# A six-stage transformer kernel: its first attention's queries sent to DRAM in two parts, its setup trimmed, its output stored by quarters

## The chip, the cores and the metric

The kernel runs on one core of one Trainium2 chip, as one launch. The metric is the device time of that launch in microseconds (us). Three timed runs of the kernel before gave 3337.78, 3337.82 and 3339.60, a median of 3337.82. Its profile comes from one further execution.

## What is computed

Two layers over 32 batches of 64 tokens of 128 features, with a second input of 32 x 1601 x 128 (the context). Each step reads `x` and adds to it:

```
x = x + _L0_xattn_ref(_layernorm(x), ctx_1024, ctx_1024, mask, Wq, bq, Wk, bk, Wv, bv, Wo, bo)   # 16 heads of 8
x = x + _L0_attn_ref(_layernorm(x), ...)        # delta rule, chunked
x = x + _L0_ffn_ref(_layernorm(x), ...)         # 8 experts, top 2
x = x + _L1_xattn_ref(ctx_1024, _layernorm(x), ...)   # 8 heads of 64
x = x + _L1_attn_ref(_layernorm(x), ...)        # gated delta rule
x = x + _L1_ffn_ref(_layernorm(x), ...)         # attention over batches, 8 experts, top 2
return x
```

The first line is the stage that the change touches most:

```
qh = (q @ Wq.T + bq).reshape(Bsz, Sq, H, D).transpose(0, 2, 1, 3)
kh = (k @ Wk.T + bk).reshape(Bsz, Skv, H, D).transpose(0, 2, 1, 3)
attn = jnp.einsum('bhqd,bhkd->bhqk', qh, kh) * scale
attn = jax.nn.softmax(jnp.where(safe[:, None, None, :], attn, -jnp.inf), axis=-1)
out = jnp.einsum('bhqk,bhkd->bhqd', attn, vh)
return out.transpose(0, 2, 1, 3).reshape(Bsz, Sq, E) @ Wo.T + bo
```

## The kernel before, in words

A chain of stages works on `k.x`, the tokens in SBUF as 16 tiles of 128 x 128: setup, first cross attention (`stage_xattn0`), delta rule, experts, second cross attention, second delta rule, a last stage of attention and experts (`stage_ffn1`), and `stage_store`. In each stage the five engines have an instruction stream of their own, written out by hand, and meet only at semaphores; a stage ends when all engines have ended theirs. All DMAs are issued by SP, in the order of its stream.

**Setup** (L125 to L183) loads `x`, the mask, the four weights of the first attention and its biases (`boB` is the output bias, the last of eight loads counted on `ld_w0`). VectorE (DVE) turns the mask into a row of additive bias for each batch (L145, L147); SP waits for the weights, for `x` and for that bias, and writes the rows to DRAM (L138). GpSimd (POOL) makes constants; `negdiag` (128 x 1024) takes four of its instructions: two memsets and two affine selects.

**The first cross attention** runs a loop over 32 batches, software-pipelined: step b computes the probabilities and products of batch b, the row maxima of batch b+1, the keys and values of batch b+2, and turns the context of batch b+3. Before the loop stands a head, in this order on TensorE (PE): turn the context of batch 0, transpose the normalised `x` (`norm_tensor`), keys of batch 0, all queries, values of batch 0, batch 1 whole, turn batch 2, then the maxima (`tops(0, ...)`) of batch 0. In step 0 PE turns batch 3 at its sixth tile.

The normalisation goes over three engines: DVE's statistics, POOL's power (`norm_pool`, L217), then DVE's sixteen `tensor_scalar` (L210).

Scores are computed in bfloat16 with queries and keys in three parts each (a value, its remainder, the remainder's remainder). The pieces cross DRAM, so that SBUF gets them in another order. On SP's queue:

- `load(b, a)`: the context of batch b to SBUF, 768 KB and a rest (L344, L346).
- `spill(b, a, g)`: six stores of key pieces of columns 0 to 1024 (g = 0) or the other 577 (g = 1) to `KD` (L356).
- `stack(b, a, g)`: a row of the mask's bias (L362), then eight loads `KD` to `KS`, each of 96 partitions read as six pieces of 16 rows (L366), after a wait for the six spills.
- three stores of the query pieces `Q1`, `Q2`, `Q3` to `QD` (L391), each after DVE has made it. DVE makes them of all 2048 columns in four steps (L660 to L666), after all four of ScalarE's query evictions.
- `spread(lo, hi, sem)`: six loads `QD` to `QP` for a range of batches, 16 partitions each (L371).

The head's order on SP: load 0, load 1, bias rows, load 2, spill (0), the three query stores, stack (0, 0, 0), stack (0, 0, 1), spread of batches 0 to 7, spill and stack (1, 1, 0), spill and stack (1, 1, 1), spread of batches 8 to 31, load 3, and then step by step load b+4, spill and stack b+2.

`expand` (L591) makes the query operand of a batch from `QP`; the first waits for the first spread. The query pieces share the buffers `PT` of the probabilities.

**The last stage** ends with eight experts over four quarters of the tokens (`Moe`); DVE adds each expert's product into `k.x` (L1410, semaphore `ax`, 32 counts a quarter). `stage_store` then writes `k.x` to `out` with four DMAs, one for each group of 32 partitions, and waits for them.

Of the kernel before, what the change touches and what calls it, by code (L numbers as in the profile page):

```python
# [89 lines left out]
def stage_setup(k, s):  # L90
# [34 lines left out]
    with nc.Block() as block:  # L125
        @block.sync
        def _(sp):
# [22 lines left out]
        def _(pool):  # L150
            k.begin(pool)
            for t, v in ((k.ident, 0.0), (k.ones, 1.0), (k.onesb, 1.0), (k.half, -0.5), (k.heads, 1.0), (k.subhead, 1.0)):
                pool.memset(t[:, :], v).then_inc(made, 1)
            pool.memset(k.negdiag[:, :, :], 0.0).then_inc(made, 1)
            pool.wait_ge(made, 7)
            pool.affine_select(out=k.ident[:, :], in_=k.ident[:, :], compare_op=ALU.not_equal, fill=1.0, base=0,
                               pattern=[[-1, P]], channel_multiplier=1).then_inc(made, 1)
            pool.affine_select(out=k.negdiag[:, :, :], in_=k.negdiag[:, :, :], compare_op=ALU.not_equal, fill=-1.0,
                               base=-97, pattern=[[-1, 8], [0, P]], channel_multiplier=1).then_inc(made, 1)

            pool.affine_select(out=k.heads[:, :], in_=k.heads[:, :], compare_op=ALU.is_ge, fill=0.0, base=0,
                               pattern=[[-8, 16]], channel_multiplier=1).then_inc(made, 1)
# [20 lines left out]
            pool.wait_ge(made, 22)  # L183
# [57 lines left out]
def stage_xattn0(k, s):  # L241
# [41 lines left out]
    NU = 26  # L283
    PTILE = 10
# [53 lines left out]
    with nc.Block() as block:  # L338
        @block.sync
        def _(sp):  # L340
# [26 lines left out]

            def spread(lo, hi, sem):
# [30 lines left out]
            spread(8 * T, B * T, s["ldq1"])  # L399
# [10 lines left out]
        def _(pool):  # L410
# [10 lines left out]
            norm_pool(k, pool, s["n"])  # L421

# [47 lines left out]
        def _(act):  # L470
# [100 lines left out]
        def _(v):  # L571
# [105 lines left out]
            v.wait_ge(s["pz"], 6)  # L677
            topped(0, 0)
# [8 lines left out]
            step(31, 1, False, False)  # L687
            v.tensor_tensor(k.x[:, :, :], k.x[:, :, :], k.boB[:, :].unsqueeze(1).to_broadcast([P, NT, D]), ALU.add).then_inc(s["x"], 1)
# [194 lines left out]
def xattn0_sems(k):  # L883
    s = {n: k.sem("a0_" + n) for n in ("ld0", "ld1", "ldq0", "ldq1", "qw", "kw0", "kw1", "mz", "q3", "qe0", "w", "wc", "q", "qc", "pz", "kz", "cmade", "y", "x")}
# [2043 lines left out]
```

## Time and profile before

| | before |
|---|---|
| median of three timed runs | 3337.82 us |
| the profiled execution, its own time | 3342.74 us |
| its span | 3340.9 us |
| mean granted TensorE clock | 0.947 |
| PE busy | 3005.6 us (90%) |
| DVE, ScalarE, POOL busy | 2094.8, 1513.2, 1965.1 us |
| DMA moved | 232.46 MB, 70 GB/s on average |

The page cuts the span into 40 slices of 83.5 us; each digit is a tenth of the slice:

```profile
PE   4799999999999779998899999999999778888788
```

"DVE" is VectorE, "ACT" ScalarE, "POOL" GpSimd, "SPq" the queue of SyncE, which only issues DMAs; its time is that of issuing. In the timelines consecutive instructions of one line are merged into one row with a count, whose duration runs from the first's start to the last's end. A DMA share of 1.00 is all 16 DMA engines busy.

### The profile page before, as it was taken

The numbers are of one execution on the slowest core, as the hardware profiler recorded it, in microseconds if no ns is written. First come the engines' busy times: TensorE is split into PE (matmuls) and PEld (weight loads), VectorE is DVE, ScalarE is ACT, GpSimd is POOL, SyncE is SP. The second block draws the span as 40 slices with busy tenths as digits, with TensorE's granted clock in tenths as the row PEclk, the third lists the DMA queues.
The fourth block names the chain that finished last, engine by engine and source line by source line (L and its number), as shares of the span: only waits on it lengthen the run. The fifth ranks groups of instructions, "written<-read, shape, count | busy, mean of one in ns | idle before, by whom it ended". The sixth has DMA issues, their size and how long they took to land. (4 is left out here: it accounts for less than half of the span.)

```text
span 3340.9 us, 61822 instructions
## 1 busy us (share of the span) xinstructions
PE 3005.6 (90%) x19853; PEld 1784.6 (53%) x19900; DVE 2094.8 (63%) x4572; ACT 1513.2 (45%) x2411; POOL 1965.1 (59%) x1260
## 2 busy tenths in 40 slices
PE   4799999999999779998899999999999778888788
PEld 2355555555555667764444444444444357777456
DVE  4577777777777552126767776777675366666652
ACT  2466666666666313325344444444444231112633
POOL 4478778778778320004788888888888425433500
PEclk8799999999999789998999999999999888888789
DMA  6755555555553010001000000000000000000300
GB/s 169 178 174 185 195 175 184 193 177 183 193 179 111 3 42 9 0 15 41 20 30 20 29 20 29 20 29 20 29 20 10 8 1 0 0 0 1 79 1 13
DMA packets 147586, 232.46 MB, mean 70 GB/s; under 512 B 16548, under 2 KB 85228, under 8 KB 147501
## 3 DMA queue, kind: packets, MB, share of 16 engines
q1 hardware_dynamic: 147500, 231.36, 21.7%
q8 instruction: 49, 0.80, 0.1%
q14 instruction: 37, 0.30, 0.0%
HBM read 147.80 MB, written 83.52 MB: 69 GB/s over the span
## 5 line engine op out<-in xcount | busy, mean ns | idle before, releaser
L438 POOL TENSOR_TENSOR sb_a_acc<-sb_a_acc,sb_a_PT 128x1024 f32<-128x1024 f32 x252 | 596.7, 2368 | 38.0 <-ACT sb_a_PT L516 31.7
L599 DVE TENSOR_REDUCE sb_a_mx<-ps_a_A 128x1 f32<-128x512 f32 x768 | 506.3, 686 | 97.3 <-PE ps_a_A L759 92.2
L516 ACT ACTIVATE sb_a_PT<-ps_a_SC 128x1024 f32<-128x1024 f32 (+1 forms) x416 | 425.7, 1023 | 309.3 <-PE ps_a_SC L782 280.6
L1674 POOL TENSOR_TENSOR sb_a_acc<-sb_a_acc,sb_a_PT 128x512 f32<-128x512 f32 (+2 forms) x384 | 487.5, 1270 | 37.2 <-ACT sb_a_PT L1770 10.5
L1770 ACT ACTIVATE sb_a_PT<-ps_a_SC 128x1024 f32<-128x1024 f32 (+2 forms) x256 | 234.3, 916 | 564.3 <-PE ps_a_SC L2049 330.7
L2068 PE MATMUL ps_a_PV<-sb_a_PT,sb_a_XN 128*128 128x512 f32 (+2 forms) x896 | 435.6, 603 | 2.2 <-ACT sb_a_PT L1770 0.7
L1863 DVE TENSOR_REDUCE sb_a_mx<-ps_a_A 128x1 f32<-128x512 f32 x384 | 256.6, 679 | 280.3 <-PE ps_a_A L2024 240.1
L2049 PE MATMUL ps_a_SC<-sb_a_QX,sb_a_XT 128*128 128x512 f32 (+1 forms) x832 | 396.7, 596 | 0.1
L759 PE MATMUL ps_a_A<-sb_a_KS,sb_a_QS 97*128 97x512 bf16 x768 | 301.2, 393 | 24.1 <-DVE sb_a_QS L591 18.3
L782 PE MATMUL ps_a_SC<-sb_a_QS,sb_a_KS 105*128 105x128 bf16 (+1 forms) x3328 | 256.8, 220 | 13.4 <-DVE sb_a_QS L613 13.4
L793 PE MATMUL ps_a_PV<-sb_a_PT,sb_a_V 128*32 128x256 f32 (+1 forms) x3328 | 266.7, 392 | 0.4 <-issue 0.3
L782 PEld LDWEIGHTS ps_a_SC<-sb_a_QS,sb_a_KS 105*128 105x128 bf16 (+1 forms) x3328 | 217.4, 99 | 83.5 <-ACT sb_a_PT L516 23.2
L2049 PEld LDWEIGHTS ps_a_SC<-sb_a_QX,sb_a_XT 128*128 128x128 f32 (+1 forms) x832 | 152.2, 186 | 202.9 <-issue 200.4
L2068 PEld LDWEIGHTS ps_a_PV<-sb_a_PT,sb_a_XN 128*128 128x128 f32 (+2 forms) x896 | 163.8, 191 | 131.4 <-issue 117.3
L217 POOL TENSOR_TENSOR sb_rstd<-sb_rstd,sb_half 128x16 f32<-128x16 f32 x8 | 23.2, 2905 | 319.2 <-DVE sb_rstd L203 256.2
L982 POOL TENSOR_TENSOR sb_a4c_LT<-sb_a4c_E,sb_LV 128x512 f32<-128x512 f32 x48 | 66.6, 1393 | 240.8 <-DVE sb_a4c_QL L1011 179.0
L438 POOL TENSOR_TENSOR sb_a_acc<-sb_a_PT 128x1024 f32<-128x1024 f32 x32 | 75.4, 2358 | 212.0 <-ACT sb_a_PT L516 212.0
L1634 POOL TENSOR_TENSOR sb_a_XN<-sb_a_C,sb_a_gm 128x1536 f32<-128x1536 f32 x64 | 123.5, 1952 | 94.7 <-PE ps_a_PV L2068 94.0
L1857 DVE TENSOR_SCALAR sb_a_C<-sb_a_C,sb_a_cag,sb_a_crs 128x128 f32<-128x128 f32 (+1 forms) x416 | 170.1, 480 | 0.0
L759 PEld LDWEIGHTS ps_a_A<-sb_a_KS,sb_a_QS 97*128 97x128 bf16 x768 | 74.5, 97 | 175.4 <-DVE sb_a_mx L599 107.5
L1031 DVE TENSOR_TENSOR sb_a4c_XX<-sb_a4c_XX,ps_a4c_PP 128x1024 f32<-128x1024 f32 (+1 forms) x80 | 89.1, 1114 | 113.4 <-PE ps_a4c_PP L967 113.4
L937 ACT ACTIVATE sb_a4c_T1s<-ps_a4c_T 128x512 f32<-128x512 f32 x80 | 47.8, 597 | 244.4 <-PE ps_a4c_T L958 244.4
(530 smaller groups left out, 5902.3 us busy)
## 6 DMA issues: line engine op xcount, KB each, us to landing
sb_a_C<-in_ctx_dram SPq DMA_DIRECT2D x64, 768.0 KB
a_KD<-sb_a_K SPq DMA_DIRECT2D x192, 256.0 KB, 4.1
sb_a_KS<-a_KD SPq DMA_DIRECT2D x256, 192.0 KB
a_KD<-sb_a_K SPq DMA_DIRECT2D x192, 144.2 KB, 2.6
sb_a_KS<-a_KD SPq DMA_DIRECT2D x256, 108.2 KB
sb_a_QP<-a_QD SPq DMA_DIRECT2D x6, 384.0 KB, 16.4
sb_a_dn<-n_L_ffn_expert_down_dram SPq DMA_DIRECT2D x1, 2048.0 KB, 15.1
a_QD<-sb_a_PT SPq DMA_DIRECT2D x3, 512.0 KB, 3.0
```

Of the source, the lines that this page charges most:

```text
L438: pool.tensor_tensor(acc[:, :], first[:, :], PT[slot(a, j)][:, :], ALU.add).then_inc(s["acc"], 1)
L516: act.activation(PT[slot(a, j)][0:n, :], SC[(a + j) % 2][0:n, :], ACT.Exp).then_inc(s["exp"], 1)
L599: v.tensor_reduce(mx[:, p, c:c + 1], A[u % 2][:, :], AXX, ALU.max).then_inc(s["am"], 1)
L759: mm = pe.matmul(A[u % 2][:, :], QS[a][0:ROWM + 1, p, :], KS[a][0:ROWM + 1, p, 512 * c:512 * c + 512], start=True, stop=True)
L782: mm = pe.matmul(SC[(a + j) % 2][0:m, P * p:P * p + P], KS[a][0:ROWS, p, P * j:P * j + m], QS[a][0:ROWS, p, :], start=True, stop=True)
L793: mm = pe.matmul(PV[32 * g:32 * g + 32, 0, :], V[a][0:m, j, 32 * g:32 * g + 32], PT[slot(a, j)][0:m, G * T * g:G * T * g + G * T], start=( ...
L1674: pool.tensor_tensor(acc[a][0:m, :], first, PT[u % 4][0:m, HQ * i:HQ * i + HQ], ALU.add).then_inc(s["acc"], 1)
L1770: act.activation(PT[u % 4][0:m, 0:n], SC[u % 2][0:m, 0:n], ACT.Exp).then_inc(s["exp"], 1)
L1857: v.tensor_scalar(C[a][0:m, j, :], C[a][0:m, j, :], cag[a][0:m, j, 0:1], crs[a][0:m, j:j + 1], ALU.subtract, ALU.mult)\
L1863: v.tensor_reduce(mx[:, u % 4, u // 4:u // 4 + 1], A[u % 2][:, :], AXX, ALU.max).then_inc(s["am"], 1)
L2049: mm = pe.matmul(o, XT[a][:, col(j):col(j) + m], QX[a][:, :, :], start=True, stop=True)
L2068: mm = pe.matmul(PV[:, :], XN[a][0:m, j, :], PT[u % 4][0:m, HQ * i:HQ * i + HQ], start=(j == 0), stop=(j == NK))
```

## The change

1. In setup the load of `boB` and all four negdiag instructions leave; the store of the mask rows is issued before SP's waits for weights and `x`.
2. `boB` is loaded in the first attention, behind `load(2, 0)`; DVE waits for it only before it adds it at the stage's end. POOL makes `negdiag` there, right behind `norm_pool`, and DVE waits for it before its first use.
3. The queries are split at batch 8 (512 of 2048 columns): DVE makes the pieces of the first part after ScalarE's first eviction, then those of the second. SP stores the first part's pieces, then issues the first half of key stack 0, waits for the stores, issues the first spread, the second half of key stack 0 and the stores of the second part. It waits for those before the second spread, and ScalarE waits for them before it writes its first probabilities into the shared buffer.
4. The output leaves by quarters: SP stores four DMAs of a quarter as soon as the last expert of the quarter is added; of the last quarter SP stores two and ScalarE two. The store stage is gone.

```diff
@@ setup, SP
-            sp.dma_start(k.boB[:, :], d["L0_xattn_bo"].partition_broadcast(P)).then_inc(ld_w0, 16)
-            sp.wait_ge(ld_w0, 16 * 8)
-            sp.wait_ge(ld_x, 16)
             sp.wait_ge(s["bias"], 3)
             sp.dma_start(k.bias_rows, maskF[:, :]).then_inc(s["st_m"], 16)
+            sp.wait_ge(ld_w0, 16 * 7)
+            sp.wait_ge(ld_x, 16)
             sp.wait_ge(s["st_m"], 16)
@@ setup, POOL
-            pool.memset(k.negdiag[:, :, :], 0.0).then_inc(made, 1)
-            pool.wait_ge(made, 7)
+            pool.wait_ge(made, 6)
...
-            pool.affine_select(out=k.negdiag[:, :, :], in_=k.negdiag[:, :, :], compare_op=ALU.not_equal, fill=-1.0,
-                               base=-97, pattern=[[-1, 8], [0, P]], channel_multiplier=1).then_inc(made, 1)
...
-            pool.affine_select(out=k.negdiag[:, :, :], in_=k.negdiag[:, :, :], compare_op=ALU.not_equal, fill=-1.0,
-                               base=0, pattern=[[-1, 8], [0, P]], channel_multiplier=1).then_inc(made, 1)
-            pool.wait_ge(made, 21)
-            pool.memset(k.negdiag[96:97, :, :], 1.0).then_inc(made, 1)
@@ first attention, SP
+    SPANS = ((0, 8 * T), (8 * T, B * T))
+            def pieces(h):
+                lo, hi = SPANS[h]
+                for n, ready in enumerate((1, 3, 4)):
+                    sp.wait_ge(s["q3"], 4 * h + ready)
+                    sp.dma_start(QD[n][:, lo:hi], (Q1, Q2, Q3)[n][:, lo:hi]).then_inc(s["qw"], 16)
...
             load(2, 0)
+            sp.dma_start(k.boB[:, :], d["L0_xattn_bo"].partition_broadcast(P)).then_inc(s["ldb"], 16)
             for g in range(2):
                 spill(0, 0, g)
-            for n, ready in enumerate((1, 3, 4)):
-                sp.wait_ge(s["q3"], ready)
-                sp.dma_start(QD[n], (Q1, Q2, Q3)[n]).then_inc(s["qw"], 16)
-            for g in range(2):
-                stack(0, 0, g)
+            pieces(0)
+            stack(0, 0, 0)
             sp.wait_ge(s["qw"], 48)
-            spread(0, 8 * T, s["ldq0"])
+            spread(*SPANS[0], s["ldq0"])
+            stack(0, 0, 1)
+            pieces(1)
             for g in range(2):
                 spill(1, 1, g)
                 stack(1, 1, g)
-            spread(8 * T, B * T, s["ldq1"])
+            sp.wait_ge(s["qw"], 96)
+            spread(*SPANS[1], s["ldq1"])
             load(3, 1)
@@ first attention, POOL
             norm_pool(k, pool, s["n"])
+            pool.memset(k.negdiag[:, :, :], 0.0).then_inc(s["ng"], 1)
+            for n, base in enumerate((-97, 0)):
+                pool.wait_ge(s["ng"], n + 1)
+                pool.affine_select(out=k.negdiag[:, :, :], in_=k.negdiag[:, :, :], compare_op=ALU.not_equal, fill=-1.0,
+                                   base=base, pattern=[[-1, 8], [0, P]], channel_multiplier=1).then_inc(s["ng"], 1)
+            pool.wait_ge(s["ng"], 3)
+            pool.memset(k.negdiag[96:97, :, :], 1.0).then_inc(s["ng"], 1)
+            pool.wait_ge(s["ng"], 4)
@@ first attention, ScalarE
+            act.wait_ge(s["qw"], 96)
             probs(0, 0, 0)
@@ first attention, DVE
-            v.wait_ge(s["qc"], NT // 4)
-            v.tensor_copy(Q1, QT).then_inc(s["q3"], 1)
...
+            for h, (lo, hi) in enumerate(SPANS):
+                q, q1, q2, q3 = (t[:, lo:hi] for t in (QT, Q1, Q2, Q3))
+                v.wait_ge(s["qc"], (1, NT // 4)[h])
+                v.tensor_copy(q1, q).then_inc(s["q3"], 1)
+                v.wait_ge(s["q3"], 4 * h + 1)
+                v.tensor_tensor(q, q, q1, ALU.subtract).then_inc(s["q3"], 1)
+                v.wait_ge(s["q3"], 4 * h + 2)
+                v.tensor_copy(q2, q).then_inc(s["q3"], 1)
+                v.wait_ge(s["q3"], 4 * h + 3)
+                v.tensor_tensor(q3, q, q2, ALU.subtract).then_inc(s["q3"], 1)
...
             v.wait_ge(s["pz"], 6)
+            v.wait_ge(s["ng"], 4)
             topped(0, 0)
...
+            v.wait_ge(s["ldb"], 16)
             v.tensor_tensor(k.x[:, :, :], k.x[:, :, :], k.boB[:, :].unsqueeze(1).to_broadcast([P, NT, D]), ALU.add).then_inc(s["x"], 1)
@@ last stage, SP
+            for c in range(NT // 4):
+                wait(sp, s["ax"], 4 * E8 * (c + 1))
+                for q in range(Q4 if c < NT // 4 - 1 else Q4 // 2):
+                    sp.dma_start(by_token[q][:, 4 * c:4 * c + 4, :], k.x[B * q:B * q + B, 4 * c:4 * c + 4, :]).then_inc(s["out"], 16)
+            sp.wait_ge(s["out"], 16 * Q4 * (NT // 4))
@@ last stage, ScalarE
             m.scalar(act, s)
+            by_token, c = d["out"].rearrange("b (n q) d -> q b n d", q=Q4), NT // 4 - 1
+            wait(act, s["ax"], 4 * E8 * (c + 1))
+            for q in range(Q4 // 2, Q4):
+                act.dma_start(by_token[q][:, 4 * c:4 * c + 4, :], k.x[B * q:B * q + B, 4 * c:4 * c + 4, :]).then_inc(s["out"], 16)
@@ store stage, and its place in program()
-def stage_store(k, s):
...
-            for q in range(P // B):
-                sp.dma_start(by_token[q], k.x[B * q:B * q + B, :, :]).then_inc(s["stored"], 16)
-            sp.wait_ge(s["stored"], 16 * (P // B))
```

## Rows read from the trace of the kernel before

**Rows 1.** Windows: stretch, each engine's busy time (instructions), granted clock, DMA share, GB/s.

```profile
110.30:130.90 20.60, 0.67 (x10) 0.34 (x6) 1.36 (x2) 1.02 (x1) 7.21 (x5) 0.59 1.04 159
```

**Rows 2.** Timeline: start, us, engine, line, operation, [idle before <- releaser]; DVE and PE.

```profile
72.92 1.14 DVE L591 TENSOR_SCALAR sb_a_QS<-sb_a_QP,sb_a_half 96x512 bf16<-96x512 bf16 x4 [24.91 <-DMA sb_a_QP<-a_QD]
...
130.90 1.11 PE L720 MATMUL ps_a_M<-sb_ident,sb_a_C 128*128 128x128 f32 x4 [19.93 <-DMA sb_a_CR<-in_ctx_dram]
```

**Rows 3.** Timeline of the SP queue (DMA issues), 30 to 133 us.

```profile
30.67 7.20 SPq L356 DMA_DIRECT2D a_KD<-sb_a_K  x12
38.03 6.24 SPq L391 DMA_DIRECT2D a_QD<-sb_a_PT  x3
...
45.14 5.90 SPq L366 DMA_DIRECT2D sb_a_KS<-a_KD  x8
...
58.53 3.54 SPq L371 DMA_DIRECT2D sb_a_QP<-a_QD  x6
...
76.86 6.29 SPq L366 DMA_DIRECT2D sb_a_KS<-a_KD  x8
...
104.07 28.90 SPq L356 DMA_DIRECT2D a_KD<-sb_a_K  x12
```

**Rows 4.** Timeline of the setup stage: POOL, DVE and the SP queue.

```profile
2.83 1.09 POOL L158 TENSOR_SCALAR_AFFINE_SELECT sb_negdiag<-sb_negdiag 128x1024 bf16<-128x1024 bf16 x1
...
6.98 0.40 DVE L147 TENSOR_SCALAR sb_su_maskF<-sb_su_maskI 32x65 bf16<-32x65 int32 x1
...
10.55 0.95 POOL L182 MEMSET sb_negdiag<- 1x1024 bf16 x1
11.13 0.39 SPq L138 DMA_DIRECT2D out_dram<-sb_su_maskF  x1
13.37 0.36 SPq L344 DMA_DIRECT2D sb_a_C<-in_ctx_dram  x1
```

**Rows 5.** Waits of the SP queue: waiting line <- releaser: total us, times, longest.

```profile
SPq L2878 <- DMA out_dram<-sb_x: 3.2, 1, 3.2
SPq L138 <- DMA sb_boB<-in_L_xattn_bo_dram: 3.0, 1, 3.0
```

**Rows 6.** Timeline from the first normalisation to the split of the queries: POOL, DVE.

```profile
19.84 2.92 POOL L217 TENSOR_TENSOR sb_rstd<-sb_rstd,sb_half 128x16 f32<-128x16 f32 x1
22.80 4.19 DVE L210 TENSOR_SCALAR sb_hn<-sb_x,sb_mv,sb_rstd 128x128 f32<-128x128 f32 x16 [4.01 <-POOL sb_rstd L217]
...
32.30 3.65 POOL L427 TENSOR_TENSOR sb_a_K<-sb_a_RK,sb_a_K 128x512 bf16<-128x512 f32 x4 [9.54 <-ACT sb_a_K L494]
...
36.78 1.23 DVE L660 CAST sb_a_PT<-sb_hn 128x2048 bf16<-128x2048 f32 x1 [4.30 <-ACT sb_hn L543]
```

**Rows 7.** Timelines of POOL and DVE in two later stages, 1577 and 2644 us.

```profile
1577.07 11.03 POOL L1674 TENSOR_TENSOR sb_a_acc<-sb_a_acc,sb_a_PT 128x512 f32<-128x512 f32 x8
...
1578.84 10.11 DVE L1857 TENSOR_SCALAR sb_a_C<-sb_a_C,sb_a_cag,sb_a_crs 128x128 f32<-128x128 f32 x13
...
2643.83 7.42 DVE L210 TENSOR_SCALAR sb_hn<-sb_x,sb_mv,sb_rstd 128x128 f32<-128x128 f32 x16 [3.02 <-POOL sb_rstd L217]
...
2644.01 3.51 POOL L2212 MEMSET sb_a_KP<- 128x4096 f32 x1
```

**Rows 8.** Windows: a query store, a key stack, a spread (the last two values: DMA).

```profile
38.70:39.80 1.10, 0.38 (x4) 0.19 (x3) 1.10 (x1) 0.56 (x3) 0.00 (x0) 1.00 1.02 397
47.20:57.20 10.00, 4.77 (x33) 3.76 (x33) 0.81 (x2) 4.77 (x11) 8.81 (x17) 0.94 0.38 144
61.00:66.00 5.00, 0.00 (x0) 0.00 (x0) 0.00 (x0) 0.00 (x0) 2.59 (x10) 0.50 1.13 123
```

**Rows 9.** Timeline of the end.

```profile
3331.49 1.13 DVE L1410 SCALAR_TENSOR_TENSOR sb_x<-ps_a5m_D,sb_a5m_comb,sb_x 128x128 f32 x4 [0.66 <-PE ps_a5m_D L1378]
3332.89 3.58 SPq L2883 DMA_DIRECT2D out_dram<-sb_x  x4
```

**Rows 10.** The page's DMA issues: tensors, count, KB each, median us to landing.

```profile
a_KD<-sb_a_K SPq DMA_DIRECT2D x192, 144.2 KB, 2.6
```

More of the change, by code:

```diff
@@ L153, in _ @@
                 pool.memset(t[:, :], v).then_inc(made, 1)
-            pool.memset(k.negdiag[:, :, :], 0.0).then_inc(made, 1)
-            pool.wait_ge(made, 7)
+            pool.wait_ge(made, 6)
             pool.affine_select(out=k.ident[:, :], in_=k.ident[:, :], compare_op=ALU.not_equal, fill=1.0, base=0,
                                pattern=[[-1, P]], channel_multiplier=1).then_inc(made, 1)
-            pool.affine_select(out=k.negdiag[:, :, :], in_=k.negdiag[:, :, :], compare_op=ALU.not_equal, fill=-1.0,
-                               base=-97, pattern=[[-1, 8], [0, P]], channel_multiplier=1).then_inc(made, 1)
             pool.affine_select(out=k.heads[:, :], in_=k.heads[:, :], compare_op=ALU.is_ge, fill=0.0, base=0,
                                pattern=[[-8, 16]], channel_multiplier=1).then_inc(made, 1)
-            pool.wait_ge(made, 10)
+            pool.wait_ge(made, 8)
             pool.affine_select(out=k.heads[:, :], in_=k.heads[:, :], compare_op=ALU.is_ge, fill=0.0, base=7,
                                pattern=[[8, 16]], channel_multiplier=-1).then_inc(made, 1)
-            pool.wait_ge(made, 11)
+            pool.wait_ge(made, 9)
             pool.tensor_tensor(k.subhead[:, :], k.heads[:, 0:4], k.heads[:, 4:8], ALU.add).then_inc(made, 1)
             for g in (2, 3):
-                pool.wait_ge(made, 10 + g)
+                pool.wait_ge(made, 8 + g)
                 pool.tensor_tensor(k.subhead[:, :], k.subhead[:, :], k.heads[:, 4 * g:4 * g + 4], ALU.add).then_inc(made, 1)
@@ L175, in _ @@
             for g in range(4):
-                pool.wait_ge(made, 16 + g)
+                pool.wait_ge(made, 14 + g)
                 pool.memset(k.quad[32 * g:32 * g + 32, g:g + 1], 1.0).then_inc(made, 1)
-            pool.wait_ge(made, 20)
-            pool.affine_select(out=k.negdiag[:, :, :], in_=k.negdiag[:, :, :], compare_op=ALU.not_equal, fill=-1.0,
-                               base=0, pattern=[[-1, 8], [0, P]], channel_multiplier=1).then_inc(made, 1)
-            pool.wait_ge(made, 21)
-            pool.memset(k.negdiag[96:97, :, :], 1.0).then_inc(made, 1)
-            pool.wait_ge(made, 22)
+            pool.wait_ge(made, 18)
     ctx.close()
@@ L883, in xattn0_sems @@
 def xattn0_sems(k):
-    s = {n: k.sem("a0_" + n) for n in ("ld0", "ld1", "ldq0", "ldq1", "qw", "kw0", "kw1", "mz", "q3", "qe0", "w", "wc", "q", "qc", "pz", "kz", "cmade", "y", "x")}
+    s = {n: k.sem("a0_" + n) for n in ("ld0", "ld1", "ldq0", "ldq1", "qw", "ldb", "ng", "kw0", "kw1", "mz", "q3", "qe0", "w", "wc", "q", "qc", "pz", "kz", "cmade", "y", "x")}
     s.update({f"kd{a}{p}": k.sem(f"a0_kd{a}{p}") for a in range(2) for p in range(2)})
@@ L2554, in ffn1_sems @@
 def ffn1_sems(k):
-    s = {n: k.sem("a5_" + n) for n in ROUTE_SEMS + ("st", "sth", "ldx", "ldh", "ldw", "lde", "cm", "cb", "wt", "wc", "wk", "q", "qc", "v", "vc", "vz", "xh")}
+    s = {n: k.sem("a5_" + n) for n in ROUTE_SEMS + ("st", "sth", "ldx", "ldh", "ldw", "lde", "cm", "cb", "out", "wt", "wc", "wk", "q", "qc", "v", "vc", "vz", "xh")}
     for n in MOE_SEMS + ("kp", "ka", "sc", "dx", "ds", "ex", "su", "rc", "pt", "pv", "r2", "nr", "zt", "zc", "pr", "hx"):
@@ L2868, in stage_ffn1 @@
     ctx.close()
-def store_sems(k):
-    return {"stored": k.sem("stored")}
-def stage_store(k, s):
-    nc = k.nc
-    with nc.Block() as block:
-        @block.sync
-        def _(sp):
-            by_token = k.dram["out"].rearrange("b (n q) d -> q b n d", q=P // B)
-            for q in range(P // B):
-                sp.dma_start(by_token[q], k.x[B * q:B * q + B, :, :]).then_inc(s["stored"], 16)
-            sp.wait_ge(s["stored"], 16 * (P // B))
 def program(nc, dram):
     stages = [(setup_sems, stage_setup), (xattn0_sems, stage_xattn0), (delta0_sems, stage_delta0), (moe0_sems, stage_moe0),
-              (xattn1_sems, stage_xattn1), (delta1_sems, stage_delta1), (ffn1_sems, stage_ffn1), (store_sems, stage_store)]
+              (xattn1_sems, stage_xattn1), (delta1_sems, stage_delta1), (ffn1_sems, stage_ffn1)]
     with ExitStack() as ctx:
@@ L2894, in program @@
             k.run(sems, body)
-        nc.clear_and_free_semaphores(k.done + k.stage)
+        nc.clear_and_free_semaphores(k.stage)
 INPUTS = [
```

6 lines of the change are left out of this document (removed).

## The prediction

> **What bounds the kernel now.** I read the page first: its slices show PE (TensorE) short of full work near the start, at full work up to about 1100 us, and an empty end. The windows by stage say what the worst of it is worth: from 110.30 to 130.90 us PE works 0.67 of 20.6 us [rows 1]. The change touches only the first 150 us and the last 8, so what lies between is taken as a block that moves with whatever starts it.
>
> The timeline of the start shows what starts it. PE waits twice. The first wait ends when the spread queries land: VectorE (DVE) idles 24.91 us until 72.92 for QP, and PE's first maxima follow [rows 2]. The second ends when the context of batch 3 lands: PE's transposes at 130.90 had waited 19.93 us for it [rows 2]. The second comes later, so moving the first pays nothing unless the second moves too. Batch 3 is loaded by `load(3, 1)`, the last of the head's work on the SP queue, behind both halves of the key stacks of two batches and both spreads. What counts is how much sooner **the SP queue and the DMA engines behind it** get through that list, whose issues the timeline of SP shows [rows 3], not how much sooner batch 0 can start.
>
> **The change part by part.** The sums are made against the profiled execution, 3342.74 us with a span of 3340.9. The median of the three timed runs is 3337.82, 4.92 lower; I take the differences from the profile and put them on the median.
>
> *Setup.* SP issues the mask store at 11.13, after a wait of 3.0 us for boB, and the next stage's first load follows at 13.37, 2.24 later [rows 4, 5]. With boB gone and the store ahead of the waits, it needs only the bias, which DVE ends at 6.98 + 0.40 = 7.38: issued near 7.45, it ends the stage at 9.7 if it lands as fast, 3.7 sooner. It now shares the engines with the tail of the weights, so I take 3.5; bounds 2.5 and 3.7. GpSimd (POOL) does not decide: it ended at 10.55 + 0.95 = 11.5 and loses four negdiag instructions, 0.95 + 1.09 + 1.09 + 0.95 = 4.08 us [rows 4]. The boB load goes behind `load(2, 0)`, where SP idles until 30.67; nothing.
>
> *negdiag moved.* Its four instructions now follow the power L217 on POOL, which ends at 19.84 + 2.92 = 22.76. POOL's next work stands at 32.30, so on POOL's own queue they are free. But the same power releases DVE's sixteen L210, 4.19 us from 22.80 [rows 6], and behind them stand PE's transposes, then in PE's order the keys of batch 0, then the spills at 30.67. The trace has this very meeting later: at 2643.83 the same sixteen L210 took 7.42 us, 3.23 longer, beside a POOL memset of 3.51 us that started 0.18 after them [rows 7]. Nor does DVE keep POOL out once it runs: the thirteen L1857 of the same shape at 1578.84 took 10.11 us beside POOL's L1674 [rows 7]; at L210's pace, 4.19 / 16 = 0.26 each, they are 3.4 us. So 6.7 us went in the 9.26 us until POOL's row ended (1577.07 + 11.03 = 1588.10), 0.72 of the meeting; the first case gives 3.23 of 3.69, 0.88. For 4.08 us that is 2.9 to 3.6. I take **3.4 us lost**, near the second, which has the same DVE instructions and a memset. Bounds: 0.95, if DVE keeps the port after the first memset, and 4.1, if it gets nothing done in between. This gives back the whole of the setup.
>
> The Trainium skill speaks against this move: "SBUF — State Buffer", section "Who interferes with whom", says that a DVE copy, cast or tensor_scalar in a two-port mode and a GpSimd instruction block each other for a whole instruction, and whichever issues first goes first. The trace agrees, since the memset of 3.51 us held L210. By that rule alone the loss is at most the 4.08, and the sum would be 0.7 us less of a gain.
>
> *Queries in two parts.* SP stood in three QD stores from 38.03 for 6.24 us, waiting for DVE, whose first of four steps took 1.23 us for 2048 columns and began at 36.78 [rows 3, 6]. Four steps of a quarter need about 1.8 us (from 36.78 to the 44.27 of the last store are 7.5) and no longer wait for the other three quarters of ScalarE. Even if POOL's pieces from 32.30 on hold them up by an instruction of about 1 us they are ready near 37.87, when the spills end (30.67 + 7.20). Three stores at 0.45 or so (the spread's six take 3.54, 0.59 each) put the first stack at 39.4 instead of 44.3: **4.9 us sooner on SP** [rows 3]. Then follow the first half of the stack, the spread at about 46 instead of 58.53, the second half, three stores of the other 384 KB parts, and spill (1, 1, 0).
>
> The spread lands about 12 us sooner, like its issue. That is worth nothing by itself: PE then waits for batch 3 some 10 us longer. For batch 3 the DMA engines count. While a key stack moves, the share of the 16 engines is 0.38 at 144 GB/s [rows 8]: about six are full and ten idle, and each later transfer has a share that queues behind those six. The spread makes all slow (1.13 of the engines at 123 GB/s in 61 to 66 [rows 8]). From the first stack issue at 45.14 until SP was released for stack (1, 1, 0) at 76.86 passed 31.72 us, which hold both stack halves, one spread with its slowing, and a spill [rows 3]. The new order holds the same, and inside it three stores of 384 KB: 1.18 MB at the 397 GB/s of the old ones [rows 8] = 3.0 us. So SP is released 4.9 - 3.0 = 1.9, say **2.0 us sooner**, and from there to `load(3, 1)` all is issued in the old order. Bounds: 5.1, if those stores hide on the ten idle engines, and nothing, if the spread slows the two-kilobyte stack rows more than the short ones that it met before.
>
> The new waits: ScalarE's for 96 on qw stands before its first probabilities, with only the eviction of values (1, 1, 3) and then step 0 behind it, which PE waits for; its stores are issued before spill (1, 1, 0), PE's maxima end some 15 us later, and batch 3 is later still. SP's own for 96 before the second spread, and DVE's for negdiag and boB, are met long before. All cost nothing.
>
> *Output by quarters.* DVE's last instruction ends at 3331.49 + 1.13 = 3332.62; the store stage begins its four issues of 256 KB at 3332.89, which take 3.58, SP waits another 3.2, and 1.2 us of clean-up follow [rows 9, 5]. Now three quarters go out during the experts. The last has four stores of 64 KB, two on SP and two on ScalarE, whose work is done. Two issues at 0.45 start the second at 3333.1; the nearest landing, of 144 KB from SBUF to DRAM, takes 2.6 [rows 10], and I take 2.3, so 3335.4, and with 1.2 the end is at 3336.6: **4.3 us saved**. Bounds 3.3 (ScalarE's issues late by 1) and 5.0. That the earlier quarters slow the experts I price at nothing: these run without transfers, and DMA idles; a slowdown of 0.5 us would be inside the bounds.
>
> Sum: -3.5 + 3.4 - 2.0 - 4.3 = **-6.4 us**: 3331.4 on the median, about 3336.3 in a profiled execution.
>
> **The rivals.** (1) *The port is hardly fought for*: DVE is held by the first memset only, 0.95 instead of 3.4: -8.9, 3329.0. For it speaks that POOL waits on its own semaphore after each of the four; against, that POOL's chained additions at 1577.07 wait so too and still got in. (2) *The queue gives all its lead*: 5.1 instead of 2.0: -9.5, 3328.3. Against: the six engines are full. (3) *The queue gives nothing*: -4.4, 3333.4. For it: the spread now runs beside two-kilobyte rows. (4) *Batch 3 is not the bound* and the start counts in full, 12 us: -3.5 + 3.4 - 12 - 4.3 = -16.4, 3321.4. Against: the 19.93 us. (5) *Slower*: SP is blocked at the head of full rings. At 104.07 twelve spills took 28.90 us, 2.41 each, against 0.60 at 30.67 [rows 3]. If the nine issues of stores and spill that now stand ahead of stack (1, 1, 0) went at that pace while the engines starve, 9 x 1.8 = 16.3 us, the queue would lose 14.3 instead of gaining 2: -3.5 + 3.4 + 14.3 - 4.3 = +9.9, 3347.7. From 8.4 us of blocking on the kernel is slower. Against: SP waited for the landing before 76.86 in any case, so it has slack. (6) That the change doesn't do what it says could only be ScalarE's two stores coming late: the 3.3 above.
>
> **How the numbers follow.** Forecast 0.58 (its own range 3329.5 to 3333.2), rival 1 0.16, rival 2 0.07, rival 3 0.12, rival 4 0.03, rival 5 0.04. The predicted time is the forecast's, 3331.4. The range 3327.8 to 3334.6 leaves out rivals 4 and 5 and the far ends of 1 to 3. A measurement of this kernel can tell about 0.2%, here 6.7 us, so the line for faster lies at 3331.1, just below the forecast: 0.26 of its 0.58 and rivals 1, 2 and 4 make 0.52 faster by more; the rest of the forecast and rival 3 make 0.44 within; slower 0.04.
>
> **What would show it.** Setup: the first context load near 9.9 instead of 13.37. Port: sixteen L210 of 7 to 8 us beside four negdiag rows; at 4.2 to 5.2 rival 1 holds. Queue: the first transfer of stack (1, 1, 0) about 2 us ahead of 76.86; PE's wait for batch 3 near 30 us, ended near 129; if PE does not wait there, rival 4. Tail: from DVE's last end to the span's end near 4.0 instead of 8.3. The prediction is wrong if the stretch from 150 us to the experts' end is anything but a plain shift.

## The result, and the profile after

| kernel | median us | runs | ratio to the kernel before, 95% interval |
|---|---|---|---|
| before | 3339.18 | 18 | |
| changed | 3331.53 | 18 | 0.9977, 0.9970 to 0.9985 |
| changed, a second measurement | 3331.45 | 11 | 0.9980, 0.9971 to 0.9989 (before: 3337.78, 30 runs) |

The change takes off 7.65 us by the first pair of medians and 6.33 by the second; 6.4 were predicted. The profiled execution after has a span of 3330.6 us, against 3340.9.

The timeline of the changed kernel, SP's queue first, then POOL, DVE and PE, each in order of time, answers to [rows 2 to 4], [rows 6] and [rows 9]:

```profile
7.55 0.43 SPq L135 DMA_DIRECT2D out_dram<-sb_su_maskF  x1
10.32 0.35 SPq L335 DMA_DIRECT2D sb_a_C<-in_ctx_dram  x1
31.09 7.28 SPq L347 DMA_DIRECT2D a_KD<-sb_a_K  x12
38.41 1.43 SPq L364 DMA_DIRECT2D a_QD<-sb_a_PT  x3
40.73 5.91 SPq L357 DMA_DIRECT2D sb_a_KS<-a_KD  x8
46.68 2.84 SPq L369 DMA_DIRECT2D sb_a_QP<-a_QD  x6
50.81 10.92 SPq L357 DMA_DIRECT2D sb_a_KS<-a_KD  x8
61.77 1.97 SPq L364 DMA_DIRECT2D a_QD<-sb_a_PT  x3
75.59 4.81 SPq L357 DMA_DIRECT2D sb_a_KS<-a_KD  x6
...
101.26 0.43 SPq L335 DMA_DIRECT2D sb_a_C<-in_ctx_dram  x1
...
3326.98 0.79 SPq L2645 DMA_DIRECT2D out_dram<-sb_x  x2
3326.99 0.88 ACTq L2726 DMA_DIRECT2D out_dram<-sb_x  x2
...
19.65 0.96 POOL L421 MEMSET sb_negdiag<- 128x1024 bf16 x1
20.76 2.38 POOL L424 TENSOR_SCALAR_AFFINE_SELECT sb_negdiag<-sb_negdiag 128x1024 bf16<-128x1024 bf16 x2 [0.15 <-POOL sb_negdiag L421]
23.20 0.95 POOL L427 MEMSET sb_negdiag<- 1x1024 bf16 x1
...
19.74 6.86 DVE L200 TENSOR_SCALAR sb_hn<-sb_x,sb_mv,sb_rstd 128x128 f32<-128x128 f32 x16 [4.01 <-POOL sb_rstd L207]
62.52 1.40 DVE L599 TENSOR_SCALAR sb_a_QS<-sb_a_QP,sb_a_half 96x512 bf16<-96x512 bf16 x4 [14.08 <-DMA sb_a_QP<-a_QD]
3325.83 1.12 DVE L1422 SCALAR_TENSOR_TENSOR sb_x<-ps_a5m_D,sb_a5m_comb,sb_x 128x128 f32 x4 [0.66 <-PE ps_a5m_D L1390]
...
26.93 4.45 PE L743 MATMUL ps_a_SC<-sb_a_CT,sb_w0T 128*128 128x512 f32 x8
127.00 1.11 PE L732 MATMUL ps_a_M<-sb_ident,sb_a_C 128*128 128x128 f32 x4 [26.98 <-DMA sb_a_CR<-in_ctx_dram]
```

Read four places. The setup's end: the first context load at 10.32 instead of 13.37. The port: DVE's sixteen normalisations in 6.86 us, with POOL's four negdiag instructions beside them. The queue: the first stack at 40.73, the first spread landed at 62.52 instead of 72.92, the first transfer of stack (1, 1, 0) at 75.59, and PE still waiting for batch 3, until 127.00. The tail: DVE's last instruction ends at 3325.83 + 1.12 = 3326.95, SP and ScalarE issue two stores each at once, and the span ends 3.65 us later; before it was 8.28.

The windows of the changed kernel around that wait (the fields of [rows 1], the granted clock third from the end) show what the wait is for and what it leaves:

```profile
26.00:28.50 2.50, 2.50 (x7) 1.44 (x7) 0.62 (x4) 1.20 (x2) 0.00 (x0) 1.00 0.12 40
...
100.00:110.00 10.00, 0.02 (x1) 0.00 (x0) 0.75 (x2) 0.86 (x1) 6.50 (x5) 0.58 1.05 119
127.00:132.40 5.40, 5.40 (x28) 3.05 (x28) 2.08 (x3) 1.76 (x3) 0.31 (x1) 0.50 1.06 359
132.40:150.00 17.60, 17.03 (x198) 9.84 (x198) 12.32 (x21) 10.17 (x15) 7.40 (x4) 1.00 0.39 131
```

From 100 us on all sixteen DMA engines are busy at 119 GB/s: this is the spread of batches 8 to 31, ahead of `load(3, 1)`. After it PE runs 5.4 us at a granted clock of 0.50, its 1.2 GHz level, before it is back at 1.00. The first row, with PE in the keys of batch 0, is taken up again under negdiag below.

### The profile page after: what moved, and what is told of

The parts are those of the page before. It is cut to its first block and busy times, and to the rows that moved or that the text cites. A ratio compares the mean times of both kernels' runs of the same rounds, so it can differ in the third digit from the quotient of the medians.

```text
span 3330.6 us, 61832 instructions
## 1 busy us (share of the span) xinstructions
PE 3004.0 (90%) x19853; PEld 1784.0 (54%) x19900; DVE 2098.6 (63%) x4576; ACT 1514.1 (45%) x2411; POOL 1966.0 (59%) x1260
```

## The experiments

**Both kernels once more, unchanged.** For the scatter of one profile. The kernel before has one execution here, 3333.58 us, and only its timeline is used.

> The changed kernel once more, without an edit, for a second profile and for times beside the three kernels below. The stretch from 150 us to the experts' end was no plain shift: against the kernel before, the same instructions stood 3.0 us sooner at 150 to 1064 us, 2.2 at 1240, 4.6 at 1276 to 1497, 5.4 at 1540 to 2030, 7.2 at 2063 to 2394 and 5.6 at the end. Theory A, these steps belong to the one execution that was profiled: in a second profile of the same kernel the instructions of 150 to 3100 us stand up to 2 or 3 us elsewhere against the first profile, with steps at other places, and the time of the wait for batch 3 moves too (it ended at 127.0) by up to 2 us, because the spread of the queries before it takes other times. Theory B, the change works on in later stages: the second profile stands within 0.3 us of the first at every one of these places.

> The kernel before once more, without an edit, for a second profile of its head. If batch 3's landing after its issue (28.6 us in the first profile; 25.7, 27.9, 27.9 and 27.1 in the four of the changed kernel and its kin that keep this order) is chance, it is again between 25.5 and 28.7 here and the wait for batch 3 ends between 127.9 and 131; if the old order itself makes it slower, it is above 28.3.

Rows of the changed kernel's second profile, then of the kernel before's second:

```profile
26.86 4.63 PE L743 MATMUL ps_a_SC<-sb_a_CT,sb_w0T 128*128 128x512 f32 x8
129.41 1.11 PE L732 MATMUL ps_a_M<-sb_ident,sb_a_C 128*128 128x128 f32 x4 [28.90 <-DMA sb_a_CR<-in_ctx_dram]
1107.97 3.19 DVE L187 BATCH_NORM_STATS2 sb_st<-sb_x 128x6 f32<-128x128 f32 x16 [0.54 <-PEq L329]
1496.17 3.19 DVE L187 BATCH_NORM_STATS2 sb_st<-sb_x 128x6 f32<-128x128 f32 x16 [0.63 <-DVEq L1453]
```

```profile
12.83 0.36 SPq L344 DMA_DIRECT2D sb_a_C<-in_ctx_dram  x1
29.32 7.20 SPq L356 DMA_DIRECT2D a_KD<-sb_a_K  x12
75.52 4.81 SPq L366 DMA_DIRECT2D sb_a_KS<-a_KD  x6
26.68 2.91 PE L731 MATMUL ps_a_SC<-sb_a_CT,sb_w0T 128*128 128x512 f32 x8
128.27 1.12 PE L720 MATMUL ps_a_M<-sb_ident,sb_a_C 128*128 128x128 f32 x4 [18.89 <-DMA sb_a_CR<-in_ctx_dram]
```

Theory A. In the first profile of the changed kernel the two DVE rows stand at 1107.18 and 1493.79: the same program was 0.8 us later at the first and 2.4 later at the second. The wait for batch 3 ended at 127.00 and at 129.41, in the kernel before at 130.90 [rows 2] and 128.27. From its issue to PE's first transpose batch 3 took 25.7 and 27.9 us in the changed kernel, 28.6 and 27.3 in the kernel before. So one pair of profiles can't price a term of 2 us at that wait: the first pair gives 3.9, crossing it with the second between -1.1 and 3.9. Terms have to be read between two points near each other, which the following does. The whole head shows the same: at the first row maxima behind 151 us the two profiles of the changed kernel lead those of the kernel before by 3.1, 1.7, 0.6 and -0.8 us in the four pairs, 1.1 on average. Each pair's lead is within 0.1 us of that still at 1000 us, so this scatter arises in the head and stays.

**negdiag out of the port's way.** POOL makes it behind the last `third(1, c)` instead of behind the power:

```diff
@@ first attention, POOL
             norm_pool(k, pool, s["n"])
-            pool.memset(k.negdiag[:, :, :], 0.0).then_inc(s["ng"], 1)
...
             for c in range(4):
                 third(1, c)
+            pool.memset(k.negdiag[:, :, :], 0.0).then_inc(s["ng"], 1)
...
             core_consts(k, pool, s["cmade"])
```

> negdiag's four GpSimd instructions moved behind the last third piece of the second batch, ahead of the constants, where GpSimd has 23 us of room and VectorE waits for the spread; nothing else. Theory 1, VectorE's sixteen normalisations are held by GpSimd at the port they share: they fall from 6.86 to 4.2 us, TensorE's transposes after them have no gaps, and the keys of batch 0 lose the slow second matmul that followed those gaps (their eight matmuls take 3.6 instead of 4.45); the first spill is issued at 27.6 instead of 31.09, 3.5 us sooner, and TensorE's wait for batch 3 ends 3.5 us sooner (123.5). Time 3.5 us below the changed kernel, about 3328. Rival, the sixteen are slow for a reason of their own (new addresses, the boB transfer that now runs beside them): they stay near 6.9 and nothing moves. Rival, the head regains 3.5 us and the queue gives it back, since the DMA engines, not the issues, set batch 3's landing: first spill at 27.6, batch 3 still near 127.

Measured: 3329.36 us (8 runs), 0.9969 (0.9958 to 0.9980); 2.1 us below the changed kernel of the same measurement, with intervals that overlap. Its timeline:

```profile
19.81 4.19 DVE L200 TENSOR_SCALAR sb_hn<-sb_x,sb_mv,sb_rstd 128x128 f32<-128x128 f32 x16 [4.01 <-POOL sb_rstd L207]
26.86 7.18 SPq L347 DMA_DIRECT2D a_KD<-sb_a_K  x12
123.97 1.12 PE L732 MATMUL ps_a_M<-sb_ident,sb_a_C 128*128 128x128 f32 x4 [27.58 <-DMA sb_a_CR<-in_ctx_dram]
```

And PE's weight loads for the keys of batch 0 in the changed kernel, one for each matmul:

```profile
28.64 0.34 PEld L743 LDWEIGHTS ps_a_SC<-sb_a_CT,sb_w0T 128*128 128x128 f32 x1 [0.52 <-issue]
29.49 0.34 PEld L743 LDWEIGHTS ps_a_SC<-sb_a_CT,sb_w0T 128*128 128x128 f32 x1 [0.52 <-issue]
30.18 0.19 PEld L743 LDWEIGHTS ps_a_SC<-sb_a_CT,sb_w0T 128*128 128x128 f32 x1 [0.36 <-issue]
30.61 0.19 PEld L743 LDWEIGHTS ps_a_SC<-sb_a_CT,sb_w0T 128*128 128x128 f32 x1 [0.24 <-issue]
```

The sixteen are back at 4.19 us exactly, the transposes' gaps are gone and the first spill is 4.2 us sooner. Of that 2.67 is the port. The rest is the keys of batch 0, which took 4.45 us in the changed kernel and 2.91 here. Up to about 30 us their matmuls follow each other every 0.85 us, behind it every 0.43; in norm_free it is 0.43 from the start. That is TensorE's clock, at its lower level until then. The 1.00 of the window from 26.00 to 28.50 us is not a reading: the record of the granted clock in the trace has its first entry, to 1.00, at 30.01 us, and where it has no entry the view counts 1.00. In all twelve profiles the keys take 2.91 us and half the time from their start to that first entry (here 26.93 to 30.01, so 1.54 more; in norm_free the entry stands at 24.11, before they start), to 0.01 us.

That second part is not wholly negdiag's: the keys took 3.59 to 4.63 us in the five profiles with negdiag beside the normalisation and 2.91 to 4.13 in the seven without. But from the stage's first load to the clock's rise it is 18.0 to 20.1 us in those five and 13.3 to 16.4 in the seven, more than the 2.7 by which the keys start later. Why it rises later is not shown. From the first load to the first spill it is 19.9 to 21.0 us in the five (mean 20.6) and 16.5 to 17.8 in the seven (mean 16.8): 3.7 us for negdiag at this place, 2.7 for the port and 1.0 for the clock.

**boB back in the setup**, the mask store still early:

```diff
+            sp.dma_start(k.boB[:, :], d["L0_xattn_bo"].partition_broadcast(P)).then_inc(ld_w0, 16)
             sp.wait_ge(s["bias"], 3)
             sp.dma_start(k.bias_rows, maskF[:, :]).then_inc(s["st_m"], 16)
-            sp.wait_ge(ld_w0, 16 * 7)
+            sp.wait_ge(ld_w0, 16 * 8)
...
```

> The changed kernel with the load of boB back in the setup, behind the biases, and SP's wait for it there; the mask store stays ahead of the waits. Theory 1, boB's landing and the store share the end: boB lands near 11 as before (its wait ended at 11.13), so the next stage's first load is issued at 11.3 to 11.6 instead of 10.32; moving boB is worth 1.0 to 1.3 us, and the early store the other 1.8 of the 3.05. Theory 2, boB's 64 KB also slow the mask store, which lands later: first load at 12 to 13.4, and boB is all of it.

```profile
11.57 0.35 SPq L336 DMA_DIRECT2D sb_a_C<-in_ctx_dram  x1
```

Theory 1, from one execution (3333.64 us): moving boB is worth 1.25 us (11.57 - 10.32), the early store the other 1.3 to 1.8, by which profile of before it is held against (12.83 or 13.37).

**The split alone**: the kernel before with the queries in two parts and the new order of SP's queue, `pieces(0)`, `stack(0, 0, 0)`, first spread, `stack(0, 0, 1)`, `pieces(1)`, and nothing else of the diff.

> The kernel before with the queries in two parts and the new order of SP's queue alone; setup, negdiag and the store stage as before. So the first spill should be issued at 30.67 as before, and the queue's term is read from there. Theory (the prediction's term): the first stack is issued near 39.5 instead of 44.3, the first transfer of stack (1, 1, 0) 1.5 to 2.0 us ahead of 76.86, the load of batch 3 as much ahead of 102.31, TensorE's wait for batch 3 ends 1.5 to 2.5 us ahead of 130.90 give or take 1.5 that the slow spread takes more or less in an execution; time 2 us below the kernel before. Rival 2, the queue gives all its lead: first transfer 4.9 us ahead. Rival 3, it gives nothing: 76.5 to 77.2.

Measured: 3337.53 us (11 runs), ratio 1.0000 (0.9991 to 1.0009), which neither shows nor excludes 2 us. The timeline of SP does:

```profile
30.86 7.21 SPq L357 DMA_DIRECT2D a_KD<-sb_a_K  x12
75.05 6.26 SPq L367 DMA_DIRECT2D sb_a_KS<-a_KD  x8
```

From the first spill to the first transfer of stack (1, 1, 0) pass 44.19 us. In both profiles of the old order it is 46.19 and 46.20 (76.86 - 30.67, 75.52 - 29.32), in the ten profiles with the new order 43.0 to 44.7, mean 44.0. The queue's term is 2.2 us at this point, and two rivals fall: neither all 5.1 nor nothing. Carried on from the first spill to the issue of `load(3, 1)` it is 1.7 us (71.64 us twice in the old order, a mean of 69.92 in six profiles that keep that load behind the second spread), and to the end of PE's wait for batch 3 it is 2.7 (a mean of 99.6 against 96.9, whose ranges, 99.0 to 100.2 and 95.9 to 98.2, do not meet).

**Batch 3's load ahead of the second spread**:

```diff
+            load(3, 1)
             sp.wait_ge(s["qw"], 96)
             spread(*SPANS[1], s["ldq1"])
-            load(3, 1)
```

> The load of batch 3 put ahead of the second spread in SP's queue instead of behind it; nothing else. Behind the spread it waits for 2.3 MB that move at some 120 GB/s, from 98 to 122 us. Theory 1, batch 3 bounds the head: TensorE's wait of 27 us before its transposes goes, they run near 102; the next wait is for the keys of batch 2, whose spills and first stack still come behind spread and load in the queue and land near 141 to 143, where TensorE now has its first maxima of batch 2 at 149.8. So 6 to 8 us are gained and not 25: about 3324. Rival (the prediction's fourth, turned round), batch 3 is not the bound, and the queue behind it decides alone: the first maxima of batch 2 stay at 149 to 150, time as the changed kernel. Rival, nothing comes next: the gain is over 15 us.

Measured: 3334.21 us (11 runs), 0.9986 (0.9977 to 0.9995). PE's waits in its timeline, and further down a window behind the second:

```profile
109.09 1.12 PE L732 MATMUL ps_a_M<-sb_ident,sb_a_C 128*128 128x128 f32 x4 [10.00 <-DMA sb_a_CR<-in_ctx_dram]
149.72 0.60 PE L771 MATMUL ps_a_A<-sb_a_KS,sb_a_QS 97*128 97x512 bf16 x1 [12.93 <-DMA sb_a_KS<-a_KD]
```

The first maxima of batch 2 in the changed kernel, with no wait ahead of them:

```profile
149.84 0.39 PE L771 MATMUL ps_a_A<-sb_a_KS,sb_a_QS 97*128 97x512 bf16 x1
```

```profile
150.00:155.00 5.00, 5.00 (x25) 2.20 (x24) 2.24 (x4) 2.23 (x3) 2.52 (x2) 0.50 0.84 224
```

The second expectation, the queue. Batch 3 came 18 us sooner, and PE then stood 12.93 us for the keys of batch 2, whose stack came no sooner: its first maxima are at 149.72, in the two profiles of the changed kernel at 149.84 and 151.23. Two waits of 10.00 and 12.93 us replaced one of 26.98, and TensorE came back at the lower clock twice (a mean of 0.84 from 110 to 125 us, 0.50 from 150 to 155). So batch 3 was only the first of two things at the end of one queue.

**The store stage back**: no quarters, one stage of four stores at the end.

```diff
-            for c in range(NT // 4):
-                wait(sp, s["ax"], 4 * E8 * (c + 1))
...
-            wait(act, s["ax"], 4 * E8 * (c + 1))
...
+def stage_store(k, s):
...
```

> The output's quarters undone: no stores during the experts and none on ScalarE, the store stage of before is back at the end; all else as changed. Theory, the tail is worth what the two profiles show: from VectorE's last end to the span's end 8.3 us instead of 3.65, the experts' pace unchanged, time 4.6 us above the changed kernel, about 3336. Rival, the stores of the first three quarters slow the experts by about as much as the tail gains: the last expert stages run up to 1 us faster here, and the time is less than 3.5 us above.

Measured: 3338.69 us (11 runs), 0.9995 (0.9986 to 1.0004), 7.2 above the changed kernel by medians and, by the ratios, 0.0015 of 3338 = 5.0. The end of its timeline, its span ending at 3336.9:

```profile
3226.72 1.13 DVE L1422 SCALAR_TENSOR_TENSOR sb_x<-ps_a5m_D,sb_a5m_comb,sb_x 128x128 f32 x4 [2.36 <-PE ps_a5m_D L1390]
...
3327.52 1.13 DVE L1422 SCALAR_TENSOR_TENSOR sb_x<-ps_a5m_D,sb_a5m_comb,sb_x 128x128 f32 x4 [0.66 <-PE ps_a5m_D L1390]
3328.92 3.59 SPq L2895 DMA_DIRECT2D out_dram<-sb_x  x4
```

From DVE's last end to the span's end it is 8.25 us, so the quarters are worth 4.6. The experts between these two DVE rows take 100.80 us; in the changed kernel, with the early stores, from 3225.04 to 3325.83, 100.79. They cost nothing there. This run is also the head's three terms without the tail: 0.9995 with an interval that holds 1.0000, so the times alone can't tell the head's terms from nothing; they are read from the traces.

**The second spread later.** If one queue bounds the head, what takes longest in it and is not needed should go: the spread of batches 8 to 31, 2.36 MB or 20 us at the 119 GB/s of its window, stood ahead of everything, and batches 2 to 7 don't read it. In norm_free it was cut into three of eight batches, put behind steps 0, 1 and 2, with DVE's wait moved ahead of step 5:

```diff
-            sp.wait_ge(s["qw"], 96)
-            spread(*SPANS[1], s["ldq1"])
             load(3, 1)
             step(0, 0, True, True)
-            with sp.Fori(0, 13) as i:
+            sp.wait_ge(s["qw"], 96)
+            for n in range(1, 4):
+                spread(8 * T * n, 8 * T * n + 8 * T, s["ldq1"])
+                if n < 3:
+                    step(n, n % 2, True, True)
+            with sp.Fori(1, 13) as i:
...
```

> The kernel norm_free, and in it the second spread (batches 8 to 31) cut into three of eight batches and put behind batch steps 0, 1 and 2 in SP's queue (its first two loop steps are written out for that); VectorE waits for them ahead of step 5 instead of ahead of the expansion of batch 2, since batches 2 to 7 lie in the first spread. Theory, the head is bound by the queue as a whole, in which the second spread takes 24 us at 120 GB/s ahead of batch 3's load and batch 2's stacks: without it batch 3 lands near 98 and the first half of batch 2's stack near 115, TensorE goes through step 0 with less than 5 us of waiting and stands 20 to 28 us ahead of norm_free at 150 to 1000 us; three spreads of 8 us hide in steps in which the DMA engines are used to 0.57 only. Time about 3305. Rival, the spread is hidden nowhere: its packets hold up the stacks of batches 3 to 5 and TensorE waits there instead, so that the gain at 250 us is below 8 us.

Measured: 3314.00 us (5 runs), 0.9929 (0.9916 to 0.9943): 15 us below norm_free by medians, 13 by the ratios, each against the kernel before of its own measurement.

```profile
99.47 1.11 PE L737 MATMUL ps_a_M<-sb_ident,sb_a_C 128*128 128x128 f32 x4 [3.29 <-DMA sb_a_CR<-in_ctx_dram]
157.21 0.60 PE L776 MATMUL ps_a_A<-sb_a_KS,sb_a_QS 97*128 97x512 bf16 x1 [3.19 <-DMA sb_a_KS<-a_KD]
```

The wait for batch 3 fell from 27.58 to 3.29 us, which shows the queue as the bound. The same instructions stand 24.3 us ahead of norm_free at 146 us and 12.6 at 262: half went again, against the expectation that the thirds hide: PE waited 3.2, 2.4 and 3.1 us for the stacks behind each third.

Two more places for the thirds: behind steps 2, 4 and 6, and in those steps between the two halves of the stack.

> As spread_thirds, with the three thirds of the second spread behind batch steps 2, 4 and 6 instead of 0, 1 and 2 in SP's queue, and VectorE's waits for them ahead of steps 5 and 11. spread_thirds gained 24.1 us on norm_free at 157 us and had 12.4 left at 262: TensorE waited 3.2, 2.4 and 3.1 us for the key stacks of batches 3, 4 and 5, each of which then stood behind a third of the spread. Theory, the queue has no lead yet in those steps and gains about 10 us of it in each later step (DMA engines 0.57 used), so that thirds put later hide: 20 to 25 us of the 24 stay at 300 us, time 6 to 10 us below spread_thirds, 3304 to 3308. Rival, the stacks of batches 3 to 5 were late for the compressed head itself and not for the thirds: TensorE waits there as before and 12 to 14 us stay, time as spread_thirds, 3312 to 3315.

Measured: **3308.20 us** (5 runs), 0.9916 (0.9903 to 0.9930), the best kernel here. Its lead over norm_free was 23.1 us at 178 us, 21.4 at 262 and 16.5 at 300. The windows in which it gave back 5 of them, and the wait in them:

```profile
260.00:280.00 20.00, 19.54 (x234) 11.84 (x232) 14.70 (x24) 11.75 (x19) 15.32 (x9) 1.00 0.66 216
280.00:300.00 20.00, 17.20 (x132) 8.96 (x132) 11.81 (x20) 11.38 (x19) 13.97 (x8) 0.83 0.68 227
```

```profile
PE ps_a_A L775 <- DMA sb_a_KS<-a_KD: 2.6, 1, 2.6
```

The lead of 16.5 us at 300 misses the 20 to 25 expected; 15 are left from 374 to 1000 us, and the time came out at the slow end of the 3304 to 3308 expected.

> As spread_later, with each third of the second spread between the two halves of a step's key stack (steps 2, 4 and 6), behind SP's wait for the scores of that step, instead of behind both halves. In spread_later the lead over norm_free fell from 22.9 us at 226 us to 15.1 at 374: TensorE waited 2.6 and 1.6 us for first halves of key stacks, and after the first of these waits the granted clock was 0.83 for 20 us, some 3.4 us more. A first half is needed about a third of a step after SP may issue it, a second half some 10 us later, so a third of 8 us ahead of the second half should hold up nothing. Theory, the position is what costs: TensorE waits under 0.8 us there, the clock stays 1.00, 21 to 23 us stay at 400 us, time 5 to 8 us below spread_later, about 3301. Rival, a third in any place of these steps holds up the next stack by its 8 us: waits of 2 us or more and a lower clock appear again, time within 3 us of spread_later.

Measured: 3316.91 us (5 runs), 0.9943 (0.9929 to 0.9957). PE's waits were 3.6, 3.7 and 3.0 us and 9.2 of its 24.5 us stayed at 374 us. The theory falls: the second half is not the one with room. The rival's waits came, and its clock (a mean of 0.93 from 250 to 300 us); its time did not: it was 8.7 us worse than spread_later. Where a third of 8 us would hide wholly was not found.

## Why the prediction was right, and where it was not

The time was met: 3331.53 for 3331.4, and each of the four terms came within 0.7 us. That the total came so near is in part luck: the setup gave 0.7 us less than was taken and negdiag cost 0.3 more, the queue and the tail gave 0.5 more, and negdiag came near its size for another reason than was given.

- *Setup*, -3.5 predicted: -3.05 by the first pair, -2.5 to -2.6 against the second profile of before. The mis-sized step is "if it lands as fast": from the store's issue to the next stage's first load it was 10.32 - 7.55 = 2.77 us instead of 2.24, and 2.73 to 3.06 in the eight profiles with the early store and without boB, where the prediction allowed 0.2 for the engines that it shares. The bounds held, the value taken was too near the better end.
- *negdiag*, +3.4: 3.7 from the first load to the first spill. The mechanism is right: take POOL out of the way and the sixteen are at 4.19. Its size was not: instead of "sixteen L210 of 7 to 8 us" they took 6.86, so the port cost 2.67 us, below the 2.9 to 3.6 that the precedents of [rows 7] gave, whose share of the meeting did not carry over. Taken one by one, six of the sixteen stand beside one of POOL's four instructions; they run 0.76 to 1.26 us instead of 0.34 and end within 0.2 us behind it, and a seventh slips in between two of them. So seven, 1.8 us of work at 0.26 each, take the 4.5 us from 19.74 to 24.22, and 2.7 are lost. What filled the sum up to 3.7 was the clock at the keys, which the prediction did not price: luck, not a step of it. The Trainium skill, "SBUF — State Buffer", section "Who interferes with whom", says that a DVE instruction in a two-port mode and a GpSimd instruction block each other for a whole instruction. The trace agrees, as these ends show; POOL's own rows are nearly as long as in the setup (0.96, 2.38 for two, 0.95, against 0.95, 1.09 each, 0.95).
- *Queue*, -2.0: 2.2 between its two points, 1.7 to 2.7 further down, and PE's wait for batch 3 of 26.98 and 28.90 us, ended at 127.00 and 129.41, where some 30 and 129 were expected; the new waits of ScalarE, DVE and SP show in no list of waits. But the step "What counts is how much sooner SP gets through that list", with batch 3 at its end as the thing waited for, was half of it: load3_first took batch 3 away and gained nothing, because the stack of batch 2 stands right behind it. The prediction's rival 4 named only the first maxima as the other candidate. Of the prediction's two sizes for this term, the 4.9 us on SP came (from the first spill to the first stack's issue 13.64 us before, 8.80 after); the 3.0 that the engines take back was got from bytes, and no run reads it apart. What the rows show in its place is SP held at the second half of the first stack, 10.92 us of issuing behind the spread instead of 6.68. Of rival 5 nothing came: the stores and spills ahead of stack (1, 1, 0) were issued in 1.97 and 4.16 us. The 8.4 us given there as the bound for a slower kernel does not follow from the prediction's own sum, by which it is 6.4.
- *Tail*, -4.3: -4.6 in two pairs of profiles, no cost in the experts, and ScalarE's stores on time (3326.99).
- *The block between* was said to move as a whole, "anything but a plain shift" would be wrong. It did not: in the first pair of profiles the changed kernel led by 3.1 us at 151 us, by 2.3 at 1237 and by 4.3 at 1494, in its second profile by 1.9 at that place, and against the second profile of before by 1.6 and -0.8. From PE's first transpose of batch 3 to DVE's last end it is 3201.7 and 3195.2 us in the two profiles of before, 3200.0 and 3201.3 in the two of the changed kernel. That step failed as a test, since two executions of one program differ there by more than the change is worth, and it speaks neither for nor against it.

Sum of the measured terms: -2.8 + 3.7 - 2.2 - 4.6 = -5.9 us (the setup as the middle of its two readings), against -7.65 and -6.33 by medians. Read in another way, the mean lead of 1.1 us at 151 us and the tail's 4.6 make 5.7.

## What to carry to other kernels

A step moved off one engine's path can land on another's: here a free slot on POOL was the one moment at which DVE needed the shared port, and the move gave back more than the shorter setup had won. When several waits end on one queue, ask what in the queue is not needed yet, not which wait comes last: taking away the last wait gained nothing, and taking the 2.36 MB that were not needed yet out of the queue gained 15 us in the traces, 18 to 21 in the times (spread_later against norm_free). A column of a view can be a default: before a clock of 1.00 is believed, look whether the durations fit it. And profile the unchanged kernel twice before a difference of 2 us between two profiles is explained.

## What the runs showed of the hardware

- Loads that fill 16 partitions at a time move at some 120 GB/s with all sixteen DMA engines busy (the 100 to 110 us window), the loads and spills behind them (the window from 127 us) at 359.
- After PE's wait for batch 3 (18.9 to 28.9 us long, 10.0 in load3_first; nine profiles) the granted clock stayed at 0.50 for 3.3 to 6.3 us of full work; in the two profiles of the one changed kernel for 5.4 and 3.3. A wait of 2.6 us in spread_later was followed by 20 us at a mean of 0.83: at 0.17 of the clock some 3.4 us, more than the wait itself. That the wait caused it is inferred from their order; without the wait, norm_free ran the same stretch at 1.00.
- At the start PE runs at the lower level until the clock's first entry in the trace: the f32 matmuls of 128x512 at the keys of batch 0 follow each other every 0.85 us before it and every 0.43 behind it. It stands at 23.7 to 31.1 us in the twelve profiles, and up to it the windows print 1.00.
- A DVE normalisation that meets a POOL instruction takes up to 1.26 us instead of 0.34 and ends right behind it; four POOL instructions of 4.29 us cost the chain of sixteen 2.67.
